# Cross-attention scores in plain float32 with four heads side by side, in a decoder layer on eight cores

### What is the reference?

```python
q = heads(hs @ Wq.T + bq); k = heads(ctx @ Wk.T + bk); v = heads(ctx @ Wv.T + bv)
scores = clip(einsum('bhsd,bhtd->bhst', q, k) / sqrt(32), -50, 50)
scores = clip(where(attend, scores, -10000.0), -50, 50)
probs = softmax(scores); probs = probs / (probs.sum(-1) + 1e-8)
ctx = einsum('bhst,bhtd->bhsd', probs, v)
delta = clip(residual_scale, 0, 0.3) * (merge(ctx) @ Wo.T + bo)
x = x + layernorm(delta) * ln_gamma + ln_beta
```

### What was edited?

Keys and queries of the cross-attention are no longer split: ScalarE writes each once, in float32, and the low parts fall away. A step is now one batch row and one tile of the context, six steps in all, with all 16 heads in it: the product of a head takes 32 rows of the array, four heads stand in four row groups and write to four banks, and each bank gathers four heads of 112 columns. Clip and exp go by bank. The sums over the keys are made by TensorE for every step, beside the product with the values, in one accumulator bank for two heads of each group; GpSimd's sums fall away. Division and its split go by batch row, two pieces of 128 x 224 each instead of four of 128 x 112. The heads come out in another order, and the rows of the output weight are loaded in that order. The splits `f1` and `f2` are put at other places, and `f4` may be split earlier.

```diff
-CROSS_SPLITS = {3: "f1", 7: "f2"}
+CROSS_SPLITS = {0: ("f1", (0,)), 1: ("f1", (1,)), 2: ("f2", (0,)), 4: ("f2", (1,))}
...
+        def over(name, first, shape, dt=F32):
+            return nc.alloc_sbuf_tensor_at(name, shape, dt, offset=home[first])
...
-        k2_0 = [sb(f"k2_{part}", [P, KC * SE], F32R) for part in ("hi", "lo")]
+        hs = [sb(f"hs_{part}", [P, KC * SE], F32R) for part in ("hi", "lo")]
+        keys = over("keys", "hs_hi", [P, NB * KC * SE])
+        cross = over("cross", "bd_hi", [P, KC * PT + 2 * NB * QT])
+        k2 = keys[:].rearrange("p (j c s) -> p j c s", j=NB, c=KC)
+        q2 = cross[:, 0:KC * PT].rearrange("p (c n) -> p c n", c=KC)
...
-        e2 = work[0:KP, 0:2 * KT * QT].rearrange("p (b k n) -> p b k n", b=2, k=KT)
-        esum = work[0:KP, 2688:2688 + 2 * QT].rearrange("p (b n) -> p b n", b=2)
-        rz = work[:, 3584:3584 + 2 * T].rearrange("p (b t) -> p b t", b=2)
-        on = work[:, 3808:3808 + 2 * T].rearrange("p (b t) -> p b t", b=2)
+        e2 = work[0:KP, 0:2 * HQ * QT].rearrange("p (b h n) -> p b h n", b=2, h=HQ)
+        rz = cross[:, KC * PT:KC * PT + NB * QT].rearrange("p (b h t) -> p b h t", b=2 * NB, h=2)
+        on = cross[:, KC * PT + NB * QT:KC * PT + 2 * NB * QT].rearrange("p (b h t) -> p b h t", b=2 * NB, h=2)
...
+        def out_bank(j, pair):
+            return bank[4 + 2 * j + pair]
...
-                    "f4": (("cs_ready", UNITS * KT),), "f5": (("y2_ready", 2),), "g0": (("rows_ready", TS + 1),), "g1": (("rows_ready", TS + 2),),
+                    "f4": (("x1_done", 1),), "f5": (("y2_ready", 2),), "g0": (("rows_ready", TS + 1),), "g1": (("rows_ready", TS + 2),),
...
+                    elif name == "xo":
+                        src = dram[name].rearrange("(h r) (m n) -> r h m n", h=HQ, m=KC)
+                        dst = source(name).rearrange("p (h n) -> p h n", h=HQ)
+                        hs_ = slice(2 * half, 2 * half + 2)
+                        for mt in range(KC):
+                            sp.dma_start(dst[DH * mt:DH * (mt + 1), hs_], src[:, hs_, mt]).then_inc(arrived[name, half], 16)
+                        continue
...
-            def sum_tiles(w):
...
             split_lo("f0")
-            for w in range(UNITS - 1):
-                sum_tiles(w)
-                for part in range(2):
-                    if w - 1 - part in CROSS_SPLITS:
-                        split_lo(CROSS_SPLITS[w - 1 - part], (part,))
+            split_lo("f1")
             delta_scale(0)
...
-            def cross_scores(w):
...
-            def cross_attend(w):
...
+            def cross_scores(s_):
+                j, kt = s_ // KT, s_ % KT
+                for mt in range(KC):
                     for h in range(HQ):
-                        head = u * HQ + h
-                        last = pe.matmul(bank[4 + w % 2][DH * h:DH * (h + 1), 0:T], v2[:, j, kt, head * DH:(head + 1) * DH],
-                                         e2[:, w % 2, kt, h * T:(h + 1) * T], start=kt == 0, stop=kt == KT - 1)
+                        if mt == 0 and s_:
+                            pe.wait_ge(s["clip_done"], HQ * (s_ - 1) + h + 1)
+                        r = slice(DH * h, DH * (h + 1))
+                        last = pe.matmul(bank[h][0:KP, mt * T:(mt + 1) * T], k2[r, j, mt, kt * KP:(kt + 1) * KP],
+                                         q2[r, mt, j * T:(j + 1) * T], start=True, stop=True)
+                        if mt == KC - 1:
+                            last.then_inc(s["cs_ready"], 1)
+            def cross_attend(s_):
+                j, kt = s_ // KT, s_ % KT
+                for h in range(HQ):
+                    out = out_bank(j, h // 2)
+                    pe.wait_ge(s["cexp_done"], HQ * s_ + h + 1)
+                    for sums in range(2):
+                        at = (2 * sums + h % 2) * T
+                        for mt in range(KC):
+                            head = mt * HQ + h
+                            w = ones[:, 0:DH] if sums else v2[:, j, kt, head * DH:(head + 1) * DH]
+                            last = pe.matmul(out[DH * mt:DH * (mt + 1), at:at + T], w, e2[:, s_ % 2, h, mt * T:(mt + 1) * T],
+                                             start=kt == 0 and at == 0, stop=kt == KT - 1, skip_group_check=True)
                 last.then_inc(s["cav_ready"], 1)
 
-            def cross_sums(w):
...
+                    pe.wait_ge(s["on_done"], 2 * j + 1)
                     pe.matmul(out, ones_row, bo_row, start=True, stop=False)
                 for c in parts:
-                    pe.wait_ge(s["cot_lo"], KC * j + c + 1)
+                    pe.wait_ge(s["cot_lo"], 2 * j + c // 2 + 1)
...
-            for w in range(UNITS):
...
+            pe.wait_ge(s["q2_done"], KC)
+            for s_ in range(NB * KT):
+                cross_scores(s_)
+                if s_:
+                    cross_attend(s_ - 1)
+                if s_ == KT + 1:
                     split_ready("xo")
                     pe.wait_ge(s["bo_in"], 16)
                     cross_output(0)
-                if w:
...
+            cross_attend(NB * KT - 1)
+            transpose_x(2, 0, out_bank(0, 1))
+            cross_output(1)
+            pe.wait_ge(s["clip_done"], HQ * NB * KT)
...
-            def context_keys_hi(i):
+            def context_keys(i):
                 n, mt = i // KC, i % KC
                 act.wait_ge(s["ck_ready"], i + 1)
-                act.activation(k2[n][0][:, mt], bank[4 + mt % 2][:, 0:SE], ACT.Identity, bias=bk[:, mt:mt + 1]).then_inc(s["ck_hi"], 1)
+                act.activation(k2[:, n, mt], bank[4 + mt % 2][:, 0:SE], ACT.Identity, bias=bk[:, mt:mt + 1]).then_inc(s["ck_done"], 1)
+            def cross_query(mt):
+                act.wait_ge(s["cq_ready"], mt + 1)
+                act.activation(q2[:, mt], bank[QUERY_BANK[mt]][:, 0:PT], ACT.Identity, bias=bq[:, mt:mt + 1]).then_inc(s["q2_done"], 1)
 
...
-            def cross_exp(w):
...
-            def cross_out_hi(w):
...
+            def cross_exp(s_):
+                for h in range(HQ):
+                    act.wait_ge(s["clip_done"], HQ * s_ + h + 1)
+                    act.activation(e2[:, s_ % 2, h], e2[:, s_ % 2, h], ACT.Exp, scale=SCALE).then_inc(s["cexp_done"], 1)
+            def cross_out_hi(j):
+                for p in range(2):
+                    act.wait_ge(s["on_done"], 2 * j + p + 1)
+                    act.activation(xt[0][:, 2 * p:2 * p + 2, j * T:(j + 1) * T], on[:, 2 * j + p], ACT.Copy).then_inc(s["cot_hi"], 1)
 
...
-                diagonal_hi((mt,), bank[QUERY_BANK[mt]], bq, "qbd_hi_done")
...
+                cross_query(mt)
+            for s_ in range(NB * KT):
+                cross_exp(s_)
+                if s_ == KT:
+                    cross_out_hi(0)
+                if s_ in CROSS_SPLITS:
+                    split_hi(*CROSS_SPLITS[s_])
+            x_hi(2, 0, out_bank(0, 1))
+            cross_out_hi(1)
...
-            def context_keys_lo(i):
-                n, mt = i // KC, i % KC
-                dve.wait_ge(s["ck_hi"], i + 1)
-                dve.scalar_tensor_tensor(out=k2[n][1][:, mt], in0=bank[4 + mt % 2][:, 0:SE], scalar=bk[:, mt:mt + 1],
-                                         in1=f32(k2[n][0][:, mt]), op0=ALU.add, op1=ALU.subtract).then_inc(s["ck_lo"], 1)
 
...
-            def clip(w):
...
+            def clip(s_):
+                if s_ >= 2:
+                    dve.wait_ge(s["cav_ready"], s_ - 1)
+                for h in range(HQ):
+                    dve.wait_ge(s["cs_ready"], HQ * s_ + h + 1)
+                    dve.tensor_scalar(e2[:, s_ % 2, h], bank[h][0:KP, 0:QT], bound[:, s_:s_ + 1], -CLIP / SCALE,
                                       ALU.min, ALU.max).then_inc(s["clip_done"], 1)
 
-            def cross_out(w):
...
-            def cross_out_lo(w):
...
+            def cross_out(j):
+                dve.wait_ge(s["cav_ready"], KT * (j + 1))
+                for p in range(2):
+                    parts = out_bank(j, p)[:, 0:QT].rearrange("p (s h t) -> p s h t", s=2, h=2)
+                    dve.reciprocal(rz[:, 2 * j + p], parts[:, 1]).then_inc(s["rz_done"], 1)
+                    dve.wait_ge(s["rz_done"], 2 * j + p + 1)
+                    dve.tensor_tensor(on[:, 2 * j + p], parts[:, 0], rz[:, 2 * j + p], ALU.mult).then_inc(s["on_done"], 1)
+            def cross_out_lo(j):
+                for p in range(2):
+                    dve.wait_ge(s["cot_hi"], 2 * j + p + 1)
+                    part = slice(2 * p, 2 * p + 2), slice(j * T, (j + 1) * T)
+                    dve.tensor_tensor(xt[1][:, part[0], part[1]], on[:, 2 * j + p], f32(xt[0][:, part[0], part[1]]),
+                                      ALU.subtract).then_inc(s["cot_lo"], 1)
 
...
-            for mt in range(KC):
...
+            for s_ in range(KT + 1):
+                clip(s_)
+                if s_ in CROSS_SPLITS:
+                    split_lo(*CROSS_SPLITS[s_])
+            cross_out(0)
+            cross_out_lo(0)
+            clip(KT + 1)
```

(153 more changed lines are left out.)

26 lines of the change are left out of this document (removed).

### What did one profiled run look like?

One profiled execution on the slowest core, in us unless ns is written; L12 is line 12 of the kernel. 1 busy time (PEld: TensorE's weight loads), 2 busy tenths in 40 slices (PEclk: granted clock), 3 DMA queues, 4 the chain that ended last, 5 costly groups with the idle time before them and its releaser, 6 DMA issues. The chain is left out here.

```text
span 238.1 us, 3724 instructions; the slowest of 8 cores (233.4 to 238.1 us)
## 1 busy us (share of the span) xinstructions
PE 204.6 (86%) x1416; PEld 170.9 (72%) x1416; DVE 170.9 (72%) x269; ACT 117.5 (49%) x262; POOL 93.2 (39%) x75
## 2 busy tenths in 40 slices
PE   0159999999999999999898892999999957599993
PEld 0149979888776788766575691999999956377772
DVE  2996985776453788999999988243488999798102
ACT  2258665989833345947634850335756240543000
POOL 2920000213310074067983447089917296440000
PEclk9999999999999999999999997788888886558887
DMA  5997954083402223400220173540541710000002
GB/s 116 320 303 212 111 146 163 0 260 120 154 0 88 88 88 128 139 3 1 89 89 6 52 197 104 177 149 30 179 164 51 235 81 0 0 1 0 3 0 77
DMA packets 8487, 24.55 MB, mean 103 GB/s; under 512 B 1784, under 2 KB 2040, under 8 KB 8470
## 3 DMA queue, kind: packets, MB, share of 16 engines
q1 hardware_dynamic: 8470, 24.32, 34.8%
HBM read 23.85 MB, written 0.46 MB: 102 GB/s over the span
## 5 line engine op out<-in xcount | busy, mean ns | idle before, releaser
L912 DVE TENSOR_TENSOR slot_lo<-raw,slot_hi 128x1024 fp32r<-128x1024 f32 (+1 forms) x28 | 39.2, 1409 | 4.9 <-ACT slot_hi L723 4.9
L723 ACT ACTIVATE slot_hi<-raw 128x1024 fp32r<-128x1024 f32 (+1 forms) x36 | 36.6, 1044 | 11.7 <-DMA raw<-in_wk 7.0
L95 PE MATMUL bank<-xt_hi,slot_hi 128*128 128x224 f32 x112 | 34.4, 307 | 1.9 <-DVE xt_lo L931 1.3
L97 PE MATMUL bank<-xt_hi,slot_lo 128*128 128x224 f32 x112 | 33.9, 303 | 0.0
L96 PE MATMUL bank<-xt_lo,slot_hi 128*128 128x224 f32 x112 | 33.8, 302 | 0.0
L95 PE MATMUL bank<-slot_hi,xt_hi 128*112 128x256 f32 (+1 forms) x88 | 29.3, 333 | 0.8 <-DVE xt_lo L1006 0.8
L96 PE MATMUL bank<-slot_lo,xt_hi 128*112 128x256 f32 (+1 forms) x88 | 28.7, 326 | 0.0
L97 PE MATMUL bank<-slot_hi,xt_lo 128*112 128x256 f32 (+1 forms) x88 | 28.6, 325 | 0.0
L336 POOL TENSOR_TENSOR slot_lo<-raw,slot_hi 128x1024 fp32r<-128x1024 f32 (+1 forms) x10 | 20.1, 2013 | 18.2 <-ACT slot_hi L723 18.2
L95 PEld LDWEIGHTS bank<-xt_hi,slot_hi 128*128 128x128 f32 x112 | 24.7, 221 | 2.8 <-DVE xt_lo L931 1.6
L304 POOL TENSOR_TENSOR work<-work,rtotal 112x448 f32<-112x448 f32 x8 | 7.5, 933 | 46.6 <-DVE rtotal L971 46.6
(11 more groups left out here) (145 smaller groups left out, 500.4 us busy)
## 6 DMA issues: line engine op xcount, KB each, us to landing
raw<-in_f SPq DMA_DIRECT2D x16, 512.0 KB, 3.8
raw<-in_g SPq DMA_DIRECT2D x8, 512.0 KB, 5.1
raw<-in_wk SPq DMA_DIRECT2D x2, 512.0 KB, 7.5
raw<-in_wq SPq DMA_DIRECT2D x2, 512.0 KB, 9.4
work<-in_wv SPq DMA_DIRECT2D x2, 512.0 KB, 7.0
raw<-in_xk SPq DMA_DIRECT2D x2, 512.0 KB, 9.2
raw<-in_xv SPq DMA_DIRECT2D x2, 512.0 KB, 5.6
raw<-in_wo SPq DMA_DIRECT2D x2, 512.0 KB, 4.3
```

The source lines that it names most:

```text
L95: pe.matmul(out, w[0], m[0], start=start, stop=False)
L97: return pe.matmul(out, w[1], m[0], start=False, stop=stop)
L723: act.activation(hi, src, ACT.Copy).then_inc(s["split_hi"], 1)
L912: dve.tensor_tensor(lo, src, f32(hi), ALU.subtract).then_inc(s["split_lo"], 1)
```

### How long did it take before?

| | before |
|---|---|
| time, median of 3 (lowest to highest) | 240.19 us (239.72 to 240.68) |
| span of the profiled execution, slowest core | 238.1 us |
| spans of the eight cores | 233.4 to 238.1 us |
| TensorE matmul busy | 204.6 us (86%) |
| VectorE busy | 170.9 us (72%) |
| ScalarE busy | 117.5 us (49%) |
| GpSimd busy | 93.2 us (39%) |

### Did it help?

New time over old: 1.013, so slower.

The changed kernel takes 243.2 us (242.93 to 243.68) against 240.44 us of the kernel before: ratio 1.013, 95% interval 1.0098 to 1.0162. It is slower by about 3 us. The kernel before was timed once more beside it, so its median is now of four executions. A median takes in every execution; a ratio leaves out those in which the chip was in a second, slower state. The profiled execution has a span of 241.1 us on its slowest core, against 238.1 us.

What follows compares the result with a forecast made beforehand. VectorE was taken to bound the kernel where the change acts: 6.5 us removed, less about 1.5 us at the start and some 2.5 us between steps, net 2.5 us, forecast 237.5 us, range 232 to 244.5 us.

Steps and rivals of the forecast that it cites:

- the one way to a slower kernel that it worked out: Cross-attention: score matmuls go one by one, 25 us, attends and sums 14 us; TensorE bounds, 248 us; chance of slower 0.33.
- the pricing of TensorE: Cross-attention: TensorE busy 7.38 of 8 us; in the slower case 192 scores at 0.13 us each, 384 attends and sums 14 us.
- VectorE bounds the kernel where the change acts: From 105 to 113 us VectorE is busy 7.90 of 8.00 us, and nothing else there is as full.
- the low parts of the queries: VectorE in the cross-attention: ten at 447 ns fall away, 4.5 us, and six more just ahead of the stretch.
- the reciprocals: VectorE in the cross-attention: eight of 849 ns become four of twice the width, 6.3 us instead of 6.8.
- the multiplies and low parts behind them: VectorE behind the reciprocals: halved in number, they give about 1.5 us more.
- the one at the start: Start of the cross-attention: the first score waits for all four queries, a loss of about 1.5 us.
- The one between the steps: Six steps: the last clip must free its bank before the next scores can end; VectorE idles some 2.5 us in all.
- an earlier end of the stage passes through the chain behind it: Behind the stage: the second row waits on VectorE, ending with a 3.78 us normalisation, so an earlier end passes through.
- the products of four row groups overlap: Cross-attention on TensorE: narrow attends overlap, 7.1 us for 192; only the slower case has the new scores not overlap.
- The net of 2.5 us: Cross-attention: 6.5 us removed from VectorE, less losses of about 1.5 and some 2.5 us.

### Why was the prediction wrong?

It forecast 237.5 us, 2.9 us faster; the kernel became 3 us slower. The 243.2 us lie within its range of 232 to 244.5 us, but the one way to a slower kernel that it worked out, TensorE's amount of work, is not the one that was taken.

The main cause is TensorE's clock. The change replaces the wide three-pass scores, which used all 128 rows of the array, by short groups of 32-row products with waits between them, and TensorE was granted half its clock in part of the cross-attention, a mean of 0.73 instead of 1.00 over 97 to 140 us. Both output projections then ran at 0.43 instead of 0.23 us a product, the second one for most of its twelve, and VectorE waited 4.37 us for the first of them. With 24 useless wide products put between the steps the clock stayed up until the last attend, and the kernel took 239.16 us instead of 243.2; with 24 more behind the last attend 238.43 us, 0.7% faster than the kernel before (ratio 0.9904 to 0.9954). That the added products do this by the clock, and not in some other way, is borne out by the same 48 cut to 32 rows: the clock fell among them, and the kernel took 243.94 us, part of it the time of the added products on the fallen clock. The order of the work is not the cause: with the first projection and its statistics put behind the sixth step's scores the kernel took 247.44 us, longer still. In that order the wide products won nothing (247.1 us), so what the clock costs is shown for the order of the change alone.

The step that failed is the pricing of TensorE: every term took the durations of a kernel at full clock, and the sum had no place for what the new products do to the clock, although it had read that the clock falls behind the stage (0.84 from 140 to 148 us). By the runs with and without the 48 wide products that missing term is some 4.8 us, and they moved the second row's statistics by 5.6 us.

Point by point:

- That VectorE bounds the kernel where the change acts, so that work removed from it is time won, held before (41.16 of 43 us busy) and not after (29.88). The work itself was sized about rightly: the low parts of the queries 4.5 us, the reciprocals 0.6 (four of 1.54 us, 6.2 us, where 6.3 were forecast) and the multiplies and low parts behind them 2.2 instead of 1.5, together 7.3 where 6.5 were forecast.
- Of the two losses it set against this, the one at the start was not too small: the first clip begins at 98.56 us instead of 97.88, 0.7 us later where 1.5 were forecast. The one between the steps was: VectorE waits some 9.5 us between the first clip and the last where 2.5 were forecast, and still 5.3 us in the run with the clock held by the 48 wide products. It took the weight splits for work that fills the gap between two clips. They stood behind ScalarE, which first has to finish four exponentials of a step: each of the two splits waited 1.59 us for its high part, 3.2 us together.
- Waits behind the last clip had no term. They are 5.4 us up to the second row's statistics, and 3.2 with the clock held. So even with the clock held these statistics began 1.4 us later than before (139.32 us), where the sum had them 2.5 us earlier: the net of the stage had this second fault. How much of it the 48 products themselves make was not tested.
- That an earlier end of the stage passes through the chain behind it was tried here only by a later one: 7.0 us of delay in the second row's statistics became 3.0 us at the end, because what follows them took 96.2 us instead of 100.2. The forecast had no such gain, so the error would have been larger without it; that is luck.
- That the products of four row groups overlap was right. 32 records of the first scores took 1.14 us, 36 ns each, against 37 for the attends of the kernel before (7.1 us for 192). At the pace of the wide products, 512 columns in 0.23 us, their 112 columns would take 50 ns one after another, by an estimate from these rows. So the rival it named, scores one by one in 25 us and 248 us in all, did not happen: the 192 records took 12.0 us, and 8.9 with the clock held. The Trainium skill's page "TensorEngine Tiling (Array Packing)", under "Key Properties", says that different tiles can load weights and multiply in parallel; this trace agrees, with its 36 ns.
- TensorE's amount of work was not the limit on the fallen clock: with 64 of the 192 attend and sum products of the six steps left out the kernel took 243.53 us, no less than with them.
- The net of 2.5 us, taken from the 240.19 us before, gives 237.7 us; the forecast stands 0.2 lower, without a term for it.

What stays open: how the clock loss divides between the narrowness of the products and the waits among them. The run with 32-row products shows the clock falling while TensorE is busy, and the run without the last 24 products shows it falling behind a wait, but no run here varied the one with the other fixed inside a step. Nor is it known what made the part behind the stage 4.0 us shorter.

### What carries over to other kernels?

Before wide products are replaced by small tiled ones, look at PEclk and at which products stand there while it is 1.00: the price of the change is also paid by every other product on the fallen clock, here most of all by the output projections. Where PEclk falls after the change, a few wide products with no reader, put where TensorE waits, tell within one run what the clock costs, less the time that they take themselves; a second run with narrow ones in the same places tells whether it was the clock. And work taken off the fullest engine is won only if the other engines deliver sooner; count for each of its remaining instructions who feeds it, in that engine's own order.

### What did the runs show of the hardware?

48 unread wide products, 12.8 us of TensorE's time, made a kernel 4.8 us faster; the granted clock rose with them from a mean of 0.73 to 1.00 over 97 to 140 us. The same number of 32-row products in the same places did not keep the clock and won nothing (243.94 us): TensorE was busy with them and the scores for all of 98 to 100 us, and the clock was down to a mean of 0.66 in the next microsecond, where it stayed at 1.00 with the wide ones. And the clocks of eight cores that run the same program fall at different moments: at 121 to 127 us core 0 had 1.00 and core 4 had 0.50, and their spans were 236.5 and 241.1 us.
